# Sampling nine taps: four instead of three of them fetched by index, five instead of six drawn from strips, and the turns half a tile later

## The chip, the cores and the metric

The kernel runs on one core of one Trainium2 chip. Its time is the device time of one execution in microseconds (us); lower is better. The engines are named as in the profile: PE (TensorE matmul), PEld (its weight loads), DVE (VectorE), ACT (ScalarE), POOL (GpSimd) and SP (SyncE, which here only starts transfers).

## The reference

The input x has 32 images of 32 channels, 32 x 32 pixels, in float32. Four layers follow one another, each added to its input and each fed a normalised copy of it. The last layer is the one that the change touches:

```
x = x + L0(gn(x))      # 8 x 8 patches, each with the convolution of one of 8 experts
x = x + L1(gn(x))      # 3 x 3 convolution with weights mixed per image
x = x + L2(gn(x))      # each pixel replaced by the nearest of 512 codes
x = x + L3(gn(x))      # deformable 3 x 3 convolution

# L3: each pixel has nine taps; each tap has a place (px, py) of its own
off = einsum('nchw,oc->nohw', inputs, w_grid) + b_grid
sampled = bilinear_sample(inputs, px, py)      # zero outside of the picture
out = conv(sampled, w_conv, strides=(3, 3))
```

## The kernel before

The images are worked on in eight groups of four (4 images x 32 channels fill the 128 partitions). The first three layers and the places of the taps of a group make its front, in the stages row0 to row3 and y (layer 0), features, pool, mix, conv1 (layer 1), norm2, scores, spell, pick (layer 2), norm3, rows and near (places). Layer 3 of a group is cut into 32 tiles (8 strips of 128 pixels for each of 4 images), each tile N into two halves d = 0 and 1, numbered J = 2N + d. All engines run the halves of one group between the stages of the front of the next groups: a table, PLACE, says how many halves follow each stage (25 in row0 to y, 10 from features to norm2, 20 in scores, 9 from spell to near). What has no front beside it, the last 78 halves (39 tiles), runs at the end; it is called the tail here. Each engine runs its own list in order and waits for semaphores of the others.

A tile gets its nine taps in two ways.

Six taps come from strips, three in each half. SP spreads the tile's rows z to all partitions (spread_rows); ACT makes the row weights out of them (make_tent: two passes for the distances, one for the clipping); PE multiplies them with the picture (strips, L1316); DVE multiplies the strip by the column weights near (L960); the sum over columns is made by DVE (L974) or, in the stages that ON_POOL names, by POOL with three adds (add_columns, L640, L642, L646).

The other three taps are fetched. POOL starts an indirect transfer for each (fetch, L603): 128 rows of 128 numbers, the four corners of each pixel's place with 32 channels. It is started three tiles ahead, after DVE has weighed the tile that used the buffer before. DVE multiplies by the corner shares (weighted, L968).

Then PE turns the tile: two transposes of the strip sums and four that add up the weighted corners (turn_samples, L1300 and L1303); ACT copies them (copy_samples, L719); PE convolves four tiles at once (convolve, L1285); ACT copies the result (copy_result, L715). In half(J), PE turns tile N - 1 behind the strips of (N, 1), and ACT copies the samples of tile N - 2 at the start of (N, 0).

The column weights of a whole group are made in the near stage: POOL subtracts (subtract), DVE folds (L1260), POOL clips (clip, L634). Corner numbers and shares of the fetched taps are made by DVE in corners, whose scratch tiles are floors, rests, away and place.

## Time and profile before

| what | value |
|---|---|
| time, median of 3 runs | 2036.06 us (2032.15 to 2036.64) |
| profiled execution, its own time | 2032.42 us |
| its span, first to last instruction | 2030.6 us |
| mean granted clock of TensorE | 0.912 of full |
| instructions in the span | 48767 |

An engine's busy share is the sum of its instructions' times over the span. Issue of instructions, waits for semaphores and the starting of transfers are not in it. Times inside the profile count from the first instruction of the span.

### The profile page before, as it was taken

The numbers are of one execution on the slowest core, as the hardware profiler recorded it, in microseconds if no ns is written. First come the engines' busy times: TensorE is split into PE (matmuls) and PEld (weight loads), VectorE is DVE, ScalarE is ACT, GpSimd is POOL, SyncE is SP. The second block draws the span as 40 slices with busy tenths as digits, with TensorE's granted clock in tenths as the row PEclk, the third lists the DMA queues.
The fourth block names the chain that finished last, engine by engine and source line by source line (L and its number), as shares of the span: only waits on it lengthen the run. The fifth ranks groups of instructions, "written<-read, shape, count | busy, mean of one in ns | idle before, by whom it ended". The sixth has DMA issues, their size and how long they took to land.

```text
span 2030.6 us, 48767 instructions
## 1 busy us (share of the span) xinstructions
PE 1654.4 (81%) x18498; PEld 1359.4 (67%) x18498; DVE 1469.3 (72%) x3155; ACT 1198.7 (59%) x1803; POOL 1195.4 (59%) x1578
## 2 busy tenths in 40 slices
PE   0238538988989798988989798888989898997998
PEld 0113337668956686667866687667966787677998
DVE  3137727886779777886779867886779867886776
ACT  0003135766767565766667566665767566665986
POOL 3000026677657756677557766677657765667664
PEclk9865568999989999999989999998989999998999
DMA  7754286568855696469855696558955596224552
GB/s 180 159 125 136 62 198 183 148 171 195 221 162 171 164 204 190 143 169 207 216 152 168 159 222 200 142 159 206 230 151 167 152 218 176 70 76 132 148 145 87
DMA packets 286460, 333.16 MB, mean 164 GB/s; under 512 B 215336, under 2 KB 225576, under 8 KB 282004
## 3 DMA queue, kind: packets, MB, share of 16 engines
q1 hardware_dynamic: 250756, 236.26, 45.0%
q0 software_dynamic: 28048, 80.41, 16.1%
q10 hardware_dynamic: 7424, 13.37, 1.9%
q8 instruction: 149, 2.44, 0.5%
q14 instruction: 83, 0.68, 0.1%
HBM read 256.45 MB, written 60.09 MB: 156 GB/s over the span
## 4 chain that ended last, share of the span: by engine, by line
PE 54%; DVE 13%; POOL 9%; issue 6%; DMA 6%; SPq 5%; DVEq 4%; ACT 2%; ACTq 0%; POOLq 0%
PE bank L1316 29%; PE bank L1415 7%; PE bank L1303 4%; POOL fetched L603 4%; PE bank L1373 3%; PE bank L1400 3%; PE bank L1300 2%; SPq L447 2%; DVE code L1174 2%; PE bank L1285 2%; DVEq L1173 2%; DVE onehot L1181 2%; SPq L429 2%; POOL strip L640 2%; POOL strip L642 1%
## 5 line engine op out<-in xcount | busy, mean ns | idle before, releaser
L603 POOL DMA_INDIRECT fetched<-row_pairs,corner x768 | 744.6, 970 | 524.7 <-DVE weighted L968 338.9
L1316 PE MATMUL bank<-picture,tent 128*128 128x160 f32 x6144 | 959.7, 310 | 2.8 <-issue 2.8
L1316 PEld LDWEIGHTS bank<-picture,tent 128*128 128x128 f32 x6144 | 881.5, 196 | 104.7 <-issue 67.0
L730 ACT ACTIVATE tent<-zs,row_at_sb 128x768 f32<-128x768 f32 x512 | 450.8, 928 | 36.1 <-PE bank L1316 17.7
L960 DVE TENSOR_TENSOR strip<-bank,near 128x480 f32<-128x480 f32 x512 | 333.2, 651 | 191.6 <-PE bank L1316 186.7
L734 ACT ACTIVATE tent<-tent 128x1536 f32<-128x1536 f32 x256 | 380.2, 1485 | 46.8 <-issue 23.8
L1415 PE MATMUL bank<-cb,xs 64*128 64x512 f32 x512 | 225.6, 704 | 26.0 <-DVE code L1174 17.6
L719 ACT COPY samp_t<-bank 96x384 f32<-96x384 f32 x256 | 119.9, 469 | 157.8 <-PE bank L1303 156.1
L1300 PE MATMUL bank<-ident_sb,samp 128*96 128x128 f32 x512 | 103.7, 286 | 123.2 <-ACT fin L715 47.8
L1172 DVE MAX8 top<-bank 128x8 f32<-128x512 f32 x256 | 175.6, 686 | 32.1 <-PE bank L1415 31.3
L974 DVE TENSOR_REDUCE samp<-strip 128x96 f32<-128x480 f32 x274 | 179.0, 653 | 25.7 <-PE bank L1303 0.5
L1174 DVE FIND_INDEX8 code<-top,bank 128x8 uint32<-128x512 f32 x256 | 176.7, 690 | 0.3 <-issue 0.3
L1303 PE MATMUL bank<-ident_sb,weighted 128*96 128x128 f32 x1024 | 164.0, 286 | 0.0
L798 ACT COPY xs<-xn 32x128 f32<-32x128 f32 x256 | 75.6, 295 | 149.6 <-PE bank L1415 131.7
L708 ACT ACTIVATE sd<-ve 128x1 f32<-128x1 f32 x32 | 6.5, 202 | 254.9 <-DVE ve L895 254.9
L1300 PEld LDWEIGHTS bank<-ident_sb,samp 128*96 128x96 f32 x512 | 61.6, 130 | 136.9 <-issue 99.3
L968 DVE TENSOR_TENSOR weighted<-fetched,share 128x384 f32<-128x384 f32 x256 | 147.9, 578 | 0.0
L1415 PEld LDWEIGHTS bank<-cb,xs 64*128 64x128 f32 x512 | 70.4, 207 | 100.4 <-issue 94.8
L640 POOL TENSOR_TENSOR strip<-strip 128x192 f32<-128x192 f32 x238 | 133.2, 560 | 5.7 <-DVE strip L960 0.9
L642 POOL TENSOR_TENSOR strip<-strip 128x96 f32<-128x96 f32 x238 | 119.7, 503 | 18.6
L1303 PEld LDWEIGHTS bank<-ident_sb,weighted 128*96 128x96 f32 x1024 | 124.1, 133 | 0.9
L646 POOL TENSOR_TENSOR samp<-strip 128x96 f32<-128x96 f32 x238 | 102.9, 432 | 35.0 <-POOL strip L642 1.3
(145 smaller groups left out, 1446.3 us busy)
## 6 DMA issues: line engine op xcount, KB each, us to landing
zs<-z_rows SPq DMA_DIRECT2D x256, 384.0 KB
picked_weights<-arena SPq DMA_DIRECT2D x15, 1800.0 KB
arena<-picked_weights SPq DMA_DIRECT2D x24, 720.0 KB
arena<-windows SPq DMA_DIRECT2D x288, 50.0 KB
arena<-xp SPq DMA_DIRECT2D x96, 136.0 KB
fetched<-row_pairs,corner POOLq DMA_INDIRECT x768
slice<-picked_weights SPq DMA_DIRECT2D x16, 720.0 KB
arena<-row_pairs SPq DMA_DIRECT2D x64, 160.0 KB, 5.2
```

What stands on the lines that cost most here:

```text
L603: pool.indirect_dma_start(fetched[:, N % FETCHES, k].rearrange("p q c -> p (q c)"), None, pairs_dram[b % 2], bass.IndirectOffsetOnAxis(ap= ...
L640: pool.tensor_tensor(y[:, :, 0:2], y[:, :, 0:2], y[:, :, 2:4], ALU.add).then_inc(summing, 1)
L730: act.activation(w[:, piece], zs[:, N % SPREADS, :], ACT.Abs, bias=row_at[:, piece:piece + 1])
L734: act.activation(w, w, ACT.Relu, bias=1.0, scale=-1.0).then_inc(tent_ready, 1)
L960: dve.tensor_tensor(y, STRIPS[J % 3][:, 0:DENSE * XW * C].rearrange("p (d c x) -> p d c x", d=DENSE, c=C), w.broadcast_to([128, DENSE, C, ...
L974: dve.tensor_reduce(samp[:, N % 2, PARTK * d:PARTK * (d + 1)], strip[:, J % HELD], AX.X, ALU.add).then_inc(samp_ready, 1)
L1172: dve.max(top[:, i, :], SCORES[n % 2][:, :])
L1174: dve.max_index(code[:, i, :], top[:, i, :], SCORES[n % 2][:, :]).then_inc(score_read, 1)
L1300: pe.transpose(PT[0:PARTK, 128 * r:128 * (r + 1)], samp[:, N % 2, PARTK * r:PARTK * (r + 1)], ident[:])
L1303: m = pe.matmul(PT[0:PARTK, 256:384], weighted[:, N % 2, q].rearrange("p k c -> p (k c)"), ident[:], start=(q == 0), stop=(q == CORNERS - ...
L1316: m = pe.matmul(STRIPS[j % 3][:, XW * C * e:XW * C * (e + 1)], tent[:, N % TENTS, c, DENSE * d + e], picture[:, b % 2, i, c], start=(c == ...
L1415: pe.matmul(SCORES[n % 2][:, :], xs2[half, i // 2, :], cb2[half, :], start=True, stop=True).then_inc(score_done, 1)
```

## The change

Four taps are fetched for every tile, and strips make five: three in the first half, two in the second. Tap 5, the last that strips made, is now fetched. PE's and ACT's turn, copy, convolution and result copy each come one half later, and the samples and the weighted corners get three buffers instead of two. The fold and the clip of the column distances go from DVE and POOL to ACT, as an absolute value and a clipped difference. The scratch of corners moves into q2, a part of the arena that a slice of the next group is loaded over; so SP's load of a slice waits for the corners, and their signal now comes after the shares. The function first_fetched returns 0 for every tile, since FEWER is empty.

```diff
+TURNED = 3
-FETCHED = TAPS - STRUNG
+FETCHED = 4
-        wc = sb("wc", [PARTK, 3, C])
+        wc = sb("wc", [128, 4, C])
+        columns = sb("columns", [128, IMG * TILES, STRUNG])
-        floors = sb("floors", [128, 2, IMG * TILES, FETCHED])
...
+        floors, rests, away = (q2[:, 2 * cut * n:2 * cut * (n + 1)].rearrange("p (a t k) -> p a t k", a=2, k=FETCHED)
+                               for n in range(3))
-        samp = sb("samp", [128, 2, HALVES * PARTK])
+        samp = sb("samp", [128, TURNED, HALVES * PARTK])
-        weighted = sb("weighted", [128, 2, CORNERS, FETCHED, C])
+        weighted = sb("weighted", [128, TURNED, CORNERS, FETCHED, C])
+        FEWER = ()
+        def first_fetched(N):
+            return 1 if stage_of(HALVES * N) in FEWER else 0
+        def strung(N):
+            return TAPS - FETCHED + first_fetched(N)
+        def in_half(J):
+            N, d = divmod(J, HALVES)
+            return DENSE if d == 0 else strung(N) - DENSE
...
 # SP, spread_rows
-                sp.dma_start(zs[:, N % SPREADS, :],
-                             bass.AP(src.tensor, src.offset + STRUNG * 128 * n, [[0, 128], [1, STRUNG * 128]])
+                sp.dma_start(zs[:, N % SPREADS, 0:128 * strung(N)],
+                             bass.AP(src.tensor, src.offset + STRUNG * 128 * n, [[0, 128], [1, 128 * strung(N)]])
 # SP, load_slice
                     sp.wait_ge(rows_out, 16 * k)
+                    sp.wait_ge(corner_ready, k)
 # POOL
-            def clip(g):
-                e = near[:, g % 2].rearrange("p i t d x -> p (i t d) x")
-                pool.wait_ge(folded, g + 1)
-                pool.tensor_scalar(e, e, 1.0, 0.0, ALU.add, ALU.max).then_inc(near_ready, 1)
             def add_columns(J):
                 N, d = divmod(J, HALVES)
-                y = strip[:, J % HELD]
+                n = C * in_half(J)
+                y = strip[:, J % HELD, 0:n]
...
-                if N >= 2:
-                    pool.wait_ge(samp_turned, N - 1)
+                if N >= TURNED:
+                    pool.wait_ge(samp_turned, N - TURNED + 1)
...
             def half(J):
                 N, d = divmod(J, HALVES)
                 if d == 1:
                     fetch(N + FETCHES, 0)
+                    fetch(N + FETCHES, 1)
                 if J > 0 and added_by_pool(J - 1):
                     add_columns(J - 1)
                 if d == 1:
-                    fetch(N + FETCHES, 1)
                     fetch(N + FETCHES, 2)
+                    fetch(N + FETCHES, 3)
 # ACT, half
-                if d == 0 and N > 1:
+                if d == 0 and N % SET == 2 and N > SET:
+                    copy_result(N // SET - 1)
+                if d == 1 and N > 1:
                     copy_samples(N - 2)
-                if d == HALVES - 1 and N % SET == 1 and N > SET:
-                    copy_result(N // SET - 1)
 # ACT, front
-                at("near")
+                at("near", 0, 1)
+                act.wait_ge(away_ready, g + 1)
+                e = near[:, g % 2].rearrange("p i t d x -> p (i t d x)")
+                act.activation(e, e, ACT.Abs)
+                act.drain()
+                act.activation(e, e, ACT.Relu, bias=1.0, scale=-1.0).then_inc(near_ready, 1)
+                at("near", 1)
 # DVE, half
-                dve.tensor_tensor(y, STRIPS[J % 3][:, 0:DENSE * XW * C].rearrange("p (d c x) -> p d c x", d=DENSE, c=C),
-                                  w.broadcast_to([128, DENSE, C, XW]), ALU.mult).then_inc(strip_read, 1)
+                dve.tensor_tensor(y.rearrange("p (d c) x -> p d c x", d=many),
+                                  STRIPS[J % 3][:, 0:many * XW * C].rearrange("p (d c x) -> p d c x", d=many, c=C),
+                                  w.broadcast_to([128, many, C, XW]), ALU.mult).then_inc(strip_read, 1)
...
+                    dve.wait_ge(fetched_in[N % FETCHES], 16 * fetched_by(N))
+                    if N >= TURNED:
+                        dve.wait_ge(samp_turned, N - TURNED + 1)
 # DVE, corners
-                m.then_inc(corner_ready, 1)
                 dve.drain()
                 for x in range(2):
                     for y in range(2):
...
-                        dve.tensor_tensor(share[:, g % 2, :, x, y], across, down, ALU.mult)
+                        m = dve.tensor_tensor(share[:, g % 2, :, x, y], across, down, ALU.mult)
+                m.then_inc(corner_ready, 1)
 # DVE, prepare and front
+                dve.memset(PT[:, 0:384], 0.0)
-                dve.wait_ge(away_ready, g + 1)
-                e = near[:, g % 2].rearrange("p i t d x -> p (i t) d x")
-                dve.scalar_tensor_tensor(out=e, in0=e, scalar=-1.0, in1=e, op0=ALU.mult, op1=ALU.min).then_inc(folded, 1)
 # PE, strips
-                for e in range(DENSE):
+                for e in range(in_half(j)):
 # PE, half
                 strips(N, d)
-                if d == 0 and N % SET == 1 and N > SET:
+                if d == 1 and N % SET == 1 and N > SET:
                     convolve(N // SET - 1)
-                if d == HALVES - 1 and N > 0:
-                    turn_samples(N - 1)
+                if d == 0 and N > 1:
+                    turn_samples(N - 2)
```

## Rows read from the trace of the kernel before

**Rows 1.** The page: busy time of each engine, us (share of the span).

```profile
PE 1654.4 (81%) x18498; PEld 1359.4 (67%) x18498; DVE 1469.3 (72%) x3155; ACT 1198.7 (59%) x1803; POOL 1195.4 (59%) x1578
```

**Rows 2.** Groups of instructions by line: busy us, mean ns | idle before.

```profile
L1316 PE MATMUL bank<-picture,tent 128*128 128x160 f32 x6144 | 959.7, 310 | 2.8 <-issue 2.8
...
L730 ACT ACTIVATE tent<-zs,row_at_sb 128x768 f32<-128x768 f32 x512 | 450.8, 928 | 36.1 <-PE bank L1316 17.7
...
L960 DVE TENSOR_TENSOR strip<-bank,near 128x480 f32<-128x480 f32 x512 | 333.2, 651 | 191.6 <-PE bank L1316 186.7
...
L968 DVE TENSOR_TENSOR weighted<-fetched,share 128x384 f32<-128x384 f32 x256 | 147.9, 578 | 0.0
...
L634 POOL TENSOR_SCALAR near<-near 128x960 f32<-128x960 f32 x8 | 27.4, 3422 | 4.3 <-DVE near L1260 4.3
```

**Rows 3.** Stages: us, busy PE, PEld, DVE, ACT, POOL; clock, DMA; sums over six groups.

```profile
sum 394.30, PE 376.67 PEld 356.54 DVE 285.12 ACT 278.75 POOL 237.66; mean PE 62.78 PEld 59.42 DVE 47.52 ACT 46.46 POOL 39.61
...
sum 256.70, PE 200.90 PEld 154.10 DVE 178.63 ACT 136.39 POOL 139.00; mean PE 33.48 PEld 25.68 DVE 29.77 ACT 22.73 POOL 23.17
...
sum 490.80, PE 458.02 PEld 327.79 DVE 454.56 ACT 357.55 POOL 353.21; mean PE 76.34 PEld 54.63 DVE 75.76 ACT 59.59 POOL 58.87
...
1134.70:1173.50 38.80, 28.86 (x370) 26.86 (x366) 26.00 (x56) 20.25 (x28) 32.14 (x41) 0.92 0.77 194
...
sum 230.60, PE 175.04 PEld 163.46 DVE 155.95 ACT 119.33 POOL 190.36; mean PE 29.17 PEld 27.24 DVE 25.99 ACT 19.89 POOL 31.73
...
1864.70:2015.80 151.10, 151.10 (x1298) 147.38 (x1298) 109.01 (x181) 134.85 (x157) 100.91 (x107) 0.99 0.47 135
```

**Rows 4.** The same view, one stretch of six groups.

```profile
488.21:1863.64 1375.43, 1211.82 (x13734) 1003.07 (x13733) 1073.27 (x2294) 894.16 (x1348) 923.10 (x1235) 0.95 0.67 173
```

**Rows 5.** POOL in order of time: start, us, what [idle before].

```profile
488.21 0.96 POOL L603 DMA_INDIRECT fetched<-row_pairs,corner  x1 [0.25 <-issue]
...
512.59 0.94 POOL L603 DMA_INDIRECT fetched<-row_pairs,corner  x1 [0.30 <-issue]
...
1051.50 0.98 POOL L603 DMA_INDIRECT fetched<-row_pairs,corner  x1 [7.58 <-DVE weighted L968]
...
1863.64 0.96 POOL L603 DMA_INDIRECT fetched<-row_pairs,corner  x1 [0.25 <-issue]
...
1904.87 0.94 POOL L603 DMA_INDIRECT fetched<-row_pairs,corner  x1 [0.30 <-issue]
...
2012.66 0.95 POOL L603 DMA_INDIRECT fetched<-row_pairs,corner  x1 [0.30 <-issue]
```

**Rows 6.** POOL in order of time, near the end of a group.

```profile
1149.34 0.94 POOL L603 DMA_INDIRECT fetched<-row_pairs,corner  x1 [0.30 <-issue]
1150.30 0.54 POOL L640 TENSOR_TENSOR strip<-strip 128x192 f32<-128x192 f32 x1
1150.92 0.58 POOL L642 TENSOR_TENSOR strip<-strip 128x96 f32<-128x96 f32 x1
1151.65 0.43 POOL L646 TENSOR_TENSOR samp<-strip 128x96 f32<-128x96 f32 x1
1152.29 0.96 POOL L603 DMA_INDIRECT fetched<-row_pairs,corner  x1 [0.21 <-issue]
```

**Rows 7.** PE in order of time, tail.

```profile
1899.15 3.42 PE L1316 MATMUL bank<-picture,tent 128*128 128x160 f32 x24
...
1915.81 3.42 PE L1316 MATMUL bank<-picture,tent 128*128 128x160 f32 x24
```

**Rows 8.** ACT in order of time, second norm.

```profile
1043.67 1.25 ACT L798 COPY xs<-xn 32x128 f32<-32x128 f32 x4 [1.89 <-DVE xn L906]
...
1044.95 0.27 ACT L715 COPY fin<-bank 128x128 f32<-128x128 f32 x1
```

**Rows 9.** DVE in order of time, a row stage and the end.

```profile
519.79 0.55 DVE L968 TENSOR_TENSOR weighted<-fetched,share 128x384 f32<-128x384 f32 x1
...
2022.09 0.55 DVE L968 TENSOR_TENSOR weighted<-fetched,share 128x384 f32<-128x384 f32 x1
```

More of the change, by code:

```diff
@@ L308, in build, with stage_of, fetched_by @@
             ON_POOL[name] = (0, 1)
-        def added_by_pool(J):
-            if J >= LEFT:
-                return False
-            reached = (J + SHIFT) % (HALVES * GROUP_TILES) - SHIFT
-            name = [name for name, (lo, hi) in PLACE.items() if lo <= reached < hi][0]
-            return J % HALVES in ON_POOL.get(name, ())
+        def stage_of(J):
+            if J >= LEFT:
+                return "tail"
+            reached = (J + SHIFT) % (HALVES * GROUP_TILES) - SHIFT
+            return [name for name, (lo, hi) in PLACE.items() if lo <= reached < hi][0]
+        def added_by_pool(J):
+            return J % HALVES in ON_POOL.get(stage_of(J), ())
+        FEWER = ()
[6 more added lines that the diff above has]
+            return DENSE if d == 0 else strung(N) - DENSE
+        def fetched_by(N):
+            return sum(FETCHED - first_fetched(M) for M in range(N % FETCHES, N + 1, FETCHES))
         POOL_SUMS = [0]
@@ L592, in fetch @@
                 t, i = divmod(n, IMG)
-                if n == 0 and k == 0:
+                if n == 0 and k == first_fetched(N):
                     pool.wait_ge(corner_ready, b + 1)
@@ L687, in _ @@
                 subtract(g)
-                at("near", 0, 2)
-                clip(g)
-                at("near", 2)
+                at("near")
                 if g == 0:
@@ L957, in half @@
                         dve.drain()
[L958 to L969 removed]
+                many = in_half(J)
@@ new lines, in half @@
+                y = strip[:, J % HELD, 0:C * many]
+                w = near[:, b % 2, i, t, DENSE * d:DENSE * d + many].unsqueeze(2)
+                dve.tensor_tensor(y.rearrange("p (d c) x -> p d c x", d=many),
+                                  STRIPS[J % 3][:, 0:many * XW * C].rearrange("p (d c x) -> p d c x", d=many, c=C),
+                                  w.broadcast_to([128, many, C, XW]), ALU.mult).then_inc(strip_read, 1)
+                if d == 0:
+                    at, k = FETCHED * (TILES * i + t), first_fetched(N)
+                    w = share[:, b % 2, at + k:at + FETCHED].rearrange("p k x y -> p k (x y)").unsqueeze(3)
+                    dve.wait_ge(fetched_in[N % FETCHES], 16 * fetched_by(N))
+                    if N >= TURNED:
+                        dve.wait_ge(samp_turned, N - TURNED + 1)
+                    dve.tensor_tensor(weighted[:, N % TURNED, :, k:].rearrange("p q k c -> p k q c"),
+                                      fetched[:, N % FETCHES, k:],
+                                      w.broadcast_to([128, FETCHED - k, CORNERS, C]), ALU.mult).then_inc(weighed, 1)
@@ L1248, in front @@
                 dve.drain()
-                dve.scalar_tensor_tensor(out=px, in0=u, scalar=-float(BLK), in1=px, op0=ALU.mult, op1=ALU.add
+                dve.scalar_tensor_tensor(out=columns[:], in0=u, scalar=-float(BLK), in1=px, op0=ALU.mult, op1=ALU.add
                                          ).then_inc(columns_ready, 1)
@@ L1255, in front @@
                 at("rows")
-                corners(g, every[:, :, :, STRUNG:TAPS])
-                at("near", 0, 1)
-                dve.wait_ge(away_ready, g + 1)
-                e = near[:, g % 2].rearrange("p i t d x -> p (i t d) x")
-                dve.scalar_tensor_tensor(out=e, in0=e, scalar=-1.0, in1=e, op0=ALU.mult, op1=ALU.min).then_inc(folded, 1)
-                at("near", 1)
+                corners(g, every[:, :, :, TAPS - FETCHED:])
+                at("near")
             normalise(0)
@@ L1497 @@
 LOADS = 16 * (11 + IMG)
[L1498 removed]
+LOADS_LATER = 16 * (IMG + 5 + 4)
 def constants():
```

70 lines of the change are left out of this document (33 added, 37 removed).

## The prediction, made before the change was run

> **What bounds the kernel now.** I read the page first: PE is busy for 81% of the span, POOL for 59% [rows 1], which makes PE look like the bound and POOL idle. The groups of instructions then give prices [rows 2], the table by stage shows where which engine is full [rows 3], and the order of time on POOL and PE shows what a busy share hides. A group of images takes 229.2 us: six of them lie between POOL's fetch at 488.21 and the one six groups later at 1863.64 [rows 4, 5]. By stage [rows 3], a sum over six divided by six: in the row stages PE is busy 62.8 of 65.7 us; from features to the second norm (43 us) nothing is full; in the score stage PE (76.3 of 81.8) and DVE (75.8) are level; from spell to near (38.4 us) POOL has 31.7 busy, the most of all. In the tail PE is busy for all of 151.1 us.
>
> POOL's busy time leaves something out. Each fetch runs 0.94 us, and before the next there stand 0.30 us of issue [rows 5], also where nothing is waited for, so a fetch occupies POOL for 1.25 us. A block of three adds takes 1.99 us from its first add to the next fetch, 0.46 us of it gaps (0.02, 0.08, 0.15, 0.21) [rows 6]. In the tail three fetches take 3.75 of the 4.17 us that PE gives a tile (16.66 us for four tiles) [rows 7]: POOL is already at 90% there.
>
> **What the change removes.** PE: a tile has 24 of the strip instructions (6144 over 256 tiles) and loses 4, at 959.7/6144 = 0.156 us each: 0.62 us a tile, 160 us in all if PE set every end [rows 2]. ACT's two tent steps and the copies of z to all partitions shrink by up to a sixth; the z copy loses 64 KB a tile (128 partitions by 128 floats) and the added fetch brings 64 KB (128 rows of 128 floats), so DMA load is level. DVE's product and sum of the second half have 320 instead of 480 elements, between two thirds and all of 0.65 us, and its weighting has 512 instead of 384: between 0.58 us [rows 2] and four thirds of it. I take these as cancelling; DVE and ACT have less to do per tile than POOL below. POOL loses clip, 27.4 us for eight [rows 2], and a third of the elements of the adds of second halves: 64, 32 and 32 fewer. From the first add to the third of a block 96 fewer elements cost 0.11 us less [rows 6], which gives 0.15; proportional time would give 0.5. I take 0.2, nearer to the row's slope.
>
> **What it adds.** One fetch a tile on POOL: 256 at 1.25 us, 320 us. That is twice what PE saves, so the question is where POOL has room.
>
> *Front, 488.21 to 1863.64 (192 tiles).* POOL's busy time is 923.1 us [rows 4]. With the change: 192 more fetches at 0.96 [rows 6] are 184.3, less 6 x 3.42 = 20.5 for clip, less 90 x 0.2 = 18 for the fifteen second-half add blocks of each group: 1068.9. Gaps: the 75 tiles of the row stages, without adds on POOL, 4 x 0.30 = 1.2; the 30 tiles with one block 0.3 + 0.46 + 0.3 + 0.3 = 1.36; the 87 with two 0.3 + 0.46 + 0.3 + 0.46 = 1.52; some 6 us for other POOL work: 269. POOL therefore needs 1338 us, against 1375.4 that the stretch takes. By the same count (0.90, 1.06 and 1.22 us of gaps a tile) it needs 923 + 212 now, and idles 240 us, 40 a group. After the change 6.2 us a group would be left. Stage by stage POOL needs about 66 us in the rows (now 65.7), 35 from features on (now 42.8 for the stretch), 82 in the scores (now 81.8), 39 from spell on (now 38.4): level or above in three, so PE's saving there is not paid out. Only from features to the second norm can POOL catch up, and only what its lag allows: it may not start tile N+3 before DVE has weighed N.
>
> POOL's half now issues two fetches, adds, and two more, so the add stands one fetch later; that is in the gaps above. The later turn sets the lag. It now stands behind three half tiles of strips instead of two, so POOL may finish half a tile later before PE stops, about 2 us; the third buffers of samples and weighted keep DVE from waiting for it. What moves with it: ACT's copy of the samples now comes in the second half. Where that half falls behind the second norm, ACT first waits for xn and stages four pieces: until 1044.92 [rows 8]. PE's convolution waits for that copy, with the next strips behind it; before it was the turn that waited there, for the result copy that ended at 1045.22, so one wait takes the other's place and I count no gain. I take 41 us for that stretch and a POOL lag of 2 to 4 us brought into it: 41 - 35 - 3 = 3 us of POOL idle, and 2 us elsewhere (starts of stages): 5 us a group, 30 in all. The bounds are 0 (lag always covers) and 9 (now 42.8 - 35 = 8 and nothing caught up). The fetch at 1863.64 then comes at 488.2 + 1338 + 30 = 1856, 7 us earlier (0 and 9: 1826 and 1880).
>
> *Tail.* From there 36 tiles are fetched at 4 x 1.25 = 5.00 us: 180 us, so the last fetch ends at 2036; now it ends at 2013.61 [rows 5], after 150. PE needs 4.17 - 0.62 = 3.55 us a tile and waits at each turn. Then the last fetch lands, DVE weighs (0.7), and the end follows as now: from 2022.64 [rows 9] to 2030.6, 8.0 us. The landing is not shown; 0 to 6.2 us, since at 519.79 DVE weighed, without a wait, what had been fetched by 513.53 [rows 5, 9]. I take 4. End: 2036 + 4 + 0.7 + 8.0 = 2049, 18 us above the span of 2030.6.
>
> *The rest, at nothing.* ACT's fold and clip of the distances are two passes of 960 elements, about 1.1 us each by 0.93 us for 768 [rows 2]; it waits for POOL's subtraction there, and tents, result and sample copies are queued behind. The cover: from that subtraction POOL needs some 8 us (four fetches, two blocks) to the add that PE's turn waits for. Without it 2 to 5 us a group. DVE sheds the fold. Corner scratch in q2 makes SP's load of a slice wait for the corners, which are done before the near stage ends; the same signal now comes after the shares, four products later, a row stage before its first fetch. The extra weight load and the cleared bank come before the first convolution of all, which waits for its picked weights. SP's copies of z still wait for ACT's tents, two tiles ahead of their use.
>
> **Skill, beside the trace.** The Trainium skill, "DMA: Bandwidth & Descriptors", section on the anatomy of a software-generated DMA, puts the fixed cost on completion and calls descriptor generation small. The trace differs for POOL's time: 0.94 us busy per issue. By the page a fourth fetch would be nearly free; that is the rival C. For the add blocks, "GPSIMD Engine Reference", section 3.1, gives about 2.6 cycles an element at 1.2 GHz; as an estimate by that page, 0.28 instead of 0.2 us, and a sum 7 us lower.
>
> **Rivals.** A, faster: POOL is never starved in the front. Its idle falls from 40 us a group to below 1.3 (the break-even is 2: 12 us over six groups), because lag carries over the one slack stretch. At zero the end is 2049 - 30 = 2019; if the shorter adds save 0.5 us as well, 27 less: 1992. For it: the later turn. Against: the 7.58 us that POOL waits behind the second norm now [rows 5].
> B, no change: 1.3 to 2.7 us idle a group; front's gain and tail's loss cancel.
> C: the fourth fetch does not occupy POOL, and PE's 0.62 us counts in 75 row tiles and 39 tail tiles: 2032 - 71 = 1961. Against: the 0.30 us and 0.94 us at every fetch, everywhere.
> D, slower still: PE, idle 1.45 of 5.00 us a tile in the tail, is granted 1.2 instead of 2.4 GHz. A tile then needs up to 7.1 us; over half the tail (18 tiles at 2.1) +38, 2087. Against: from spell to near PE is busy 29.2 of 38.4 us, and the granted clock is still 0.92 in one such stretch [rows 3].
> E, slower: nothing is caught up, 9 us a group: 2049 + 24 = 2073.
>
> **The numbers.** The profiled execution took 2032.4 us, 1.8 more than its span; it lies 3.6 below the median of 2036.06 (0.2%, which is also what separates a change from none here: 4 us). 18 us on the median: 2054. Chances: forecast (2040 to 2068) 0.50; D or E beyond that 0.15; B 0.13; A 0.18; C 0.04. Faster 0.22, same 0.13, slower 0.65. The range runs from 2020 (most of A's zero-idle case) to 2088 (D).
>
> **What would show it.** In the tail, POOL's fetches 1.25 us apart without waits, PE's turn waiting for weighted, four tiles in 20.0 us; in the front POOL idle of some 5 us a group, its row stages near 66 us, the second norm's convolution waiting for the sample copy. Wrong: fetches closer than 1.25 us, PE still full in the tail, or a front much shorter than 1368 us.

## The result, and the profile after

The changed kernel takes 2098.34 us (median of 10 runs, 2092.37 to 2118.72) beside 2036.03 us for the kernel before (10 runs): a ratio of 1.0328, interval 1.0291 to 1.0364. It is slower, as forecast, but by 62 us and not by 18; the forecast's range ended at 2088.

Its profiled execution has a span of 2100.5 us, 70 more than the 2030.6 of before. POOL's fetches cut it into three parts, as in the prediction: the start up to the fetch that stood at 488.21 [rows 5], the six groups from there, and the end from the fetch six groups later.

| | start | six groups | from there to the end |
|---|---|---|---|
| before | 488.2 | 1375.4 | 167.0 |
| forecast | 488.2 | 1368 | 193 |
| after | 499.1 | 1406.5 | 195.0 |
| after less before | +10.9 | +31.1 | +28.0 |

The third part is near the forecast one; the first two are where it went wrong. The page of the changed kernel, its engines and three groups of instructions (busy, mean ns | idle before, and what ended it; lines are those of the changed kernel, strips L1343, turns L1325 and L1329, convolution L1309; in the kernels with copies moved the same lines stand 14 or 16 lower):

```profile
PE 1605.6 (76%) x17474; PEld 1257.0 (60%) x17474; DVE 1432.5 (68%) x3148; ACT 1108.0 (53%) x1819; POOL 1406.6 (67%) x1827
...
L623 POOL DMA_INDIRECT fetched<-row_pairs,corner x1024 | 1002.6, 979 | 398.1 <-issue 308.9
...
L992 DVE TENSOR_TENSOR weighted<-fetched,share 128x512 f32<-128x512 f32 x256 | 188.0, 734 | 101.7 <-DMA fetched<-row_pairs,corner 101.6
...
L1309 PE MATMUL bank<-samp_t,wc 96*32 96x128 f32 (+2 forms) x1536 | 82.7, 315 | 59.3 <-ACT samp_t L734 59.3
```

PE is busy for 49 us less and ends at 76% of a longer span; POOL went from 59% to 67% [rows 1]. The last row is new: before PE's convolution PE was idle for 0.6 us in the kernel before, now for 59.3, waiting for ACT's sample copy. In part it takes the place of other waits. Over the six groups PE waited 57.9 us for ACT's copies before the change (turns for result copies 41.4, turns for sample copies 16.5) and 85.3 after it (convolution 50.5, turns 23.3 and 11.5). The stages, as in [rows 3] (sums over six groups; rows, features to second norm, scores, spell to near):

```profile
sum 422.00, PE 361.88 PEld 333.07 DVE 266.55 ACT 272.19 POOL 318.79; mean PE 60.31 PEld 55.51 DVE 44.42 ACT 45.36 POOL 53.13
...
sum 287.70, PE 208.31 PEld 150.59 DVE 185.33 ACT 124.77 POOL 206.57; mean PE 34.72 PEld 25.10 DVE 30.89 ACT 20.80 POOL 34.43
...
sum 501.90, PE 442.95 PEld 299.51 DVE 456.99 ACT 336.57 POOL 389.24; mean PE 73.82 PEld 49.92 DVE 76.17 ACT 56.10 POOL 64.87
...
sum 193.20, PE 157.19 PEld 141.67 DVE 137.27 ACT 89.88 POOL 160.11; mean PE 26.20 PEld 23.61 DVE 22.88 ACT 14.98 POOL 26.69
```

Divided by six: rows 70.3 us, features to second norm 48.0, scores 83.7, spell to near 32.2. Before it was 65.7, 42.8, 81.8 and 38.4; the forecast was 66, 41, 82 and 39. The stages are cut at PE's strips, and POOL's work lags behind them, so what one stage shows too little another shows too much: spell to near is 7 us under its forecast, the rows are 4 over theirs and the stretch from features to the second norm 7. Only the whole group, 234 us instead of 228, can be held against the forecast, and POOL's own waits tell where POOL stood still.

POOL over the whole six groups, first the windows view (span, then busy PE, PEld, DVE, ACT, POOL; clock, DMA share), then POOL's waits (total us, times, longest), after:

```profile
499.06:1905.51 1406.45, 1172.70 (x12965) 926.88 (x12964) 1043.56 (x2284) 826.45 (x1359) 1077.40 (x1421) 0.91 0.68 168
```

```profile
POOL fetched L623 <- issue: 222.0, 715, 2.9
POOL fetched L623 <- DVE weighted L992: 49.7, 25, 8.1
```

and the waits before, over the stretch of [rows 4]:

```profile
POOL fetched L603 <- DVE weighted L968: 256.2, 119, 8.9
POOL fetched L603 <- issue: 137.6, 441, 3.8
```

POOL's slack of before is nearly used up: of 256 us of waiting for weighted 50 are left. A fetch has 0.30 us ahead of it in any case, so the idle time proper is 49.7 - 25 x 0.30 = 42 us, 7.0 a group, where 5 were forecast. The other 1364 us are POOL's need: 1338 were forecast. By stage, 4.9 of the 7.0 us stand between features and the second norm, where 3 were forecast, and 2.1 elsewhere, where 2 were.

The tail. POOL, then DVE, in order of time, and the stretch as a window:

```profile
1905.51 0.96 POOL L623 DMA_INDIRECT fetched<-row_pairs,corner  x1 [0.15 <-issue]
...
2086.75 0.95 POOL L623 DMA_INDIRECT fetched<-row_pairs,corner  x1 [0.30 <-issue]
2088.01 0.95 POOL L623 DMA_INDIRECT fetched<-row_pairs,corner  x1 [0.30 <-issue]
```

```profile
2090.51 0.69 DVE L992 TENSOR_TENSOR weighted<-fetched,share 128x512 f32<-128x512 f32 x1 [2.01 <-DMA fetched<-row_pairs,corner]
```

```profile
1905.50:2089.00 183.50, 148.34 (x1198) 136.42 (x1198) 103.86 (x186) 118.89 (x158) 139.88 (x144) 0.97 0.41 112
```

36 tiles in 183.5 us are 5.10 a tile (forecast 5.00), the fetches stand 1.26 us apart, PE is idle for a fifth of the time and its granted clock stays at 0.97. What PE waits for is not its turn, as the prediction had it, but mostly its next strips, 32 us in 21 waits, which wait for DVE's product (L983); DVE stands behind the weighing there, and that behind the fetch. The last weighing starts 1.55 us after the last fetch ends at 2088.96.

Now the second norm, the place where the prediction let one wait take another's place. One group of the kernel before, ACT's root, PE and DVE:

```profile
1041.59 0.20 ACT L708 ACTIVATE sd<-ve 128x1 f32<-128x1 f32 x1 [5.07 <-DVE ve L895]
...
1045.36 0.64 PE L1300 MATMUL bank<-ident_sb,samp 128*96 128x128 f32 x2 [4.03 <-ACT fin L715]
...
1050.09 0.66 DVE L960 TENSOR_TENSOR strip<-bank,near 128x480 f32<-128x480 f32 x1 [5.13 <-PE bank L1316]
1050.66 0.55 DVE L968 TENSOR_TENSOR weighted<-fetched,share 128x384 f32<-128x384 f32 x1
```

The same place of the changed kernel: ACT,

```profile
1055.76 0.20 ACT L723 ACTIVATE sd<-ve 128x1 f32<-128x1 f32 x1 [5.76 <-DVE ve L916]
1057.85 1.25 ACT L813 COPY xs<-xn 32x128 f32<-32x128 f32 x4 [1.88 <-DVE xn L927]
1059.12 0.48 ACT L734 COPY samp_t<-bank 128x384 f32<-128x384 f32 x1
```

PE,

```profile
1059.66 1.82 PE L1309 MATMUL bank<-samp_t,wc 96*32 96x128 f32 x24 [4.70 <-ACT samp_t L734]
```

DVE, and then POOL:

```profile
1065.01 0.66 DVE L983 TENSOR_TENSOR strip<-bank,near 128x480 f32<-128x480 f32 x1 [6.22 <-PE bank L1343]
1065.58 0.68 DVE L992 TENSOR_TENSOR weighted<-fetched,share 128x512 f32<-128x512 f32 x1
```

```profile
1066.55 0.97 POOL L623 DMA_INDIRECT fetched<-row_pairs,corner  x1 [2.51 <-DVE weighted L992]
```

Read it as a chain. The sample copy needs nothing from the norm, but stands behind its root on ACT, which waits 5.76 us for DVE's variance, and behind the staging of xn. The convolution waits for the copy with the next twelve strips behind it on PE, DVE waits 6.22 us for those strips and weighs only then, and POOL may not fetch before that. POOL stands still for 2.5 us here and for up to 8.1 in other groups. The chain of before has the same shape, with the turn and the result copy in the place of the convolution and the sample copy. PE waited 4.03 us there and waits 4.70 now; from the root to the weighing 9.07 us passed and 9.82 pass now (means of six groups: 8.9 and 9.8). So one wait did take the other's place, and is a little longer.

### The profile page after: what moved, and what is told of

Same layout as the page of the kernel before. It is cut to its first block, busy times and chain, and to the rows that moved or that the text cites. A ratio compares the mean times of both kernels' runs of the same rounds, so it can differ in the third digit from the quotient of the medians.

```text
span 2100.5 us, 46998 instructions
## 1 busy us (share of the span) xinstructions
PE 1605.6 (76%) x17474; PEld 1257.0 (60%) x17474; DVE 1432.5 (68%) x3148; ACT 1108.0 (53%) x1819; POOL 1406.6 (67%) x1827
## 4 chain that ended last, share of the span: by engine, by line
PE 28%; POOL 22%; DVE 15%; issue 11%; DMA 9%; DVEq 5%; SPq 5%; ACT 3%; ACTq 1%; POOLq 0%
POOL fetched L623 16%; PE bank L1343 12%; PE bank L1442 5%; SPq L466 3%; PE bank L1427 3%; DVE code L1199 3%; DVEq L1198 2%; DMA y_patches<-yc 2%; DVE onehot L1206 2%; PE bank L1329 2%; POOL strip L656 2%; PE bank L1400 2%; DVE top L1197 2%; POOL samp L662 2%; POOL strip L658 2%
## 5 line engine op out<-in xcount | busy, mean ns | idle before, releaser
L623 POOL DMA_INDIRECT fetched<-row_pairs,corner x1024 | 1002.6, 979 | 398.1 <-issue 308.9
L1343 PE MATMUL bank<-picture,tent 128*128 128x160 f32 x5120 | 872.1, 325 | 39.1 <-DVE strip L983 31.9
L1343 PEld LDWEIGHTS bank<-picture,tent 128*128 128x128 f32 x5120 | 788.1, 208 | 150.7 <-issue 114.6
L745 ACT ACTIVATE tent<-zs,row_at_sb 128x640 f32<-128x640 f32 x512 | 394.6, 818 | 75.4 <-PE bank L1343 50.8
L983 DVE TENSOR_TENSOR strip<-bank,near 128x480 f32<-128x480 f32 (+1 forms) x512 | 288.7, 566 | 207.8 <-PE bank L1343 198.1
L749 ACT ACTIVATE tent<-tent 128x1280 f32<-128x1280 f32 x256 | 325.4, 1271 | 21.8 <-issue 1.5
L992 DVE TENSOR_TENSOR weighted<-fetched,share 128x512 f32<-128x512 f32 x256 | 188.0, 734 | 101.7 <-DMA fetched<-row_pairs,corner 101.6
L734 ACT COPY samp_t<-bank 128x384 f32<-128x384 f32 x256 | 120.8, 472 | 196.9 <-PE bank L1329 172.6
L1325 PE MATMUL bank<-ident_sb,samp 128*96 128x128 f32 (+1 forms) x512 | 106.3, 292 | 93.5 <-ACT fin L730 27.7
L999 DVE TENSOR_REDUCE samp<-strip 128x96 f32<-128x480 f32 (+1 forms) x274 | 153.7, 561 | 25.3 <-issue 0.4
L1329 PE MATMUL bank<-ident_sb,weighted 128*128 128x128 f32 x1024 | 165.4, 287 | 0.0
L1329 PEld LDWEIGHTS bank<-ident_sb,weighted 128*128 128x128 f32 x1024 | 131.1, 151 | 1.2
L1309 PE MATMUL bank<-samp_t,wc 96*32 96x128 f32 (+2 forms) x1536 | 82.7, 315 | 59.3 <-ACT samp_t L734 59.3
L1325 PEld LDWEIGHTS bank<-ident_sb,samp 128*96 128x96 f32 (+1 forms) x512 | 61.3, 127 | 106.2 <-issue 75.5
```

Source lines behind the costliest of these rows:

```text
L623: pool.indirect_dma_start(fetched[:, N % FETCHES, k].rearrange("p q c -> p (q c)"), None, pairs_dram[b % 2], bass.IndirectOffsetOnAxis(ap= ...
L745: act.activation(w[:, piece], zs[:, N % SPREADS, 0:128 * strung(N)], ACT.Abs, bias=row_at[:, piece:piece + 1])
L749: act.activation(w, w, ACT.Relu, bias=1.0, scale=-1.0).then_inc(tent_ready, 1)
L983: dve.tensor_tensor(y.rearrange("p (d c) x -> p d c x", d=many), STRIPS[J % 3][:, 0:many * XW * C].rearrange("p (d c x) -> p d c x", d=man ...
L992: dve.tensor_tensor(weighted[:, N % TURNED, :, k:].rearrange("p q k c -> p k q c"), fetched[:, N % FETCHES, k:], w.broadcast_to([128, FETC ...
L1325: pe.transpose(PT[0:rows, 128 * r:128 * (r + 1)], samp[:, N % TURNED, PARTK * r:PARTK * r + rows], ident[:])
```

## The experiments

Two theories. Theory 1 is the prediction's: POOL's time for the fourth fetch makes the loss, in the front as in the tail. Theory 2: the later turn makes much of it, since it changes which copies on ACT stand behind a norm; with POOL nearly full, each such wait is lost for good. The last two groups of runs name theories of their own. Kernels of different calls are compared by their ratios to the kernel before; a difference of 0.001 is 2.0 us. By the ratio the change costs 67 us, by the two medians 62, and between the two profiled executions 70. This table gives for each run the ratio and the three parts of its profiled execution, cut as above at the first fetch of the same two tiles. The parts are those of a single execution, which lies up to 6 us off the kernel's median, and 8 below it for three_all, 11 above it for three_old_turn and 14 above it for no_fourth_old_turn. With three fetches in the tail alone, three of the tail's tiles are fetched inside the six groups, which takes off 3 x 1.26 = 3.8 us there; beyond that, kernels that differ in the tail alone still differ by 2 to 9 us in the six groups, so smaller differences between parts say little.

| kernel | median | ratio to before | start | six groups | end |
|---|---|---|---|---|---|
| after | 2098.34 | 1.0328 [1.0291, 1.0364] | 499.1 | 1406.5 | 195.0 |
| old_turn | 2129.04 | 1.0469 [1.0406, 1.0532] | 499.5 | 1435.6 | 195.7 |
| three_all | 2045.57 | 1.0069 [1.0040, 1.0099] | 484.4 | 1387.7 | 163.7 |
| three_in_tail | 2065.72 | 1.0176 [1.0113, 1.0239] | 496.3 | 1400.4 | 164.8 |
| no_fourth_fetch | 2010.47 | 0.9887 [0.9858, 0.9917] | 488.2 | 1373.2 | 149.6 |
| copies_first | 2072.31 | 1.0182 [1.0148, 1.0217] | 493.4 | 1383.5 | 194.2 |
| three_copies_first | 2019.09 | 0.9925 [0.9898, 0.9951] | 484.8 | 1368.8 | 163.9 |
| three_old_turn | 2020.92 | 0.9940 [0.9914, 0.9966] | 489.4 | 1375.3 | 165.4 |
| no_fourth_old_turn | 1990.67 | 0.9748 [0.9712, 0.9784] | 487.1 | 1363.7 | 151.9 |
| pool_copy_first | 2091.11 | 1.0303 [1.0260, 1.0347] | 495.1 | 1404.5 | 195.5 |
| norm2_copy_first | 2080.16 | 1.0254 [1.0221, 1.0286] | 493.1 | 1386.3 | 195.6 |
| near_adds_on_dve | 2039.57 | 1.0062 [1.0022, 1.0101] | 484.0 | 1359.0 | 194.5 |
| copies_first_three_in_tail | 2033.21 | 1.0026 [0.9990, 1.0063] | 493.9 | 1370.7 | 163.9 |
| near_adds_three_in_tail | 2012.34 | 0.9910 [0.9880, 0.9941] | 482.3 | 1362.3 | 165.9 |
| three_old_copies_first | 1970.94 | 0.9715 [0.9667, 0.9762] | 476.2 | 1330.8 | 165.3 |

### The parts of the change apart

**old_turn**: turns and copies back in the halves where they stood, all else as changed. On ACT (the turns on PE alike):

```
-                if d == 0 and N % SET == 2 and N > SET:
+                if d == 0 and N > 1:
+                    copy_samples(N - 2)
+                if d == 1 and N % SET == 1 and N > SET:
                     copy_result(N // SET - 1)
-                if d == 1 and N > 1:
-                    copy_samples(N - 2)
```

> The changed kernel with PE's turn and convolution and ACT's two copies back in the halves of before; four fetches, three buffers and the fold on ACT stay. Theory 1 (POOL's throughput sets the front, wherever the turn stands): as the changed kernel, 2098 us, within 10 either way, or slower, since POOL may lag half a tile less. Theory 2 (the later turn itself delays the front: the result copy now stands behind the first norm of layer 1 on ACT, the convolution behind the copy after the second norm; the stretch from features to norm2 grew from 42.8 to 48.0 us): that stretch back to about 43 us in each of seven groups, 2098 - 35 = 2063 us.

Slower still, by 0.014 or 29 us: with four fetches the later turn helps, and theory 2's 2063 is refuted in this form. The view of waits over its six groups shows why (PE, total us, times, longest):

```profile
PE bank L1325 <- issue: 99.8, 42, 5.8
PE bank L1325 <- ACT fin L730: 55.0, 16, 5.1
PE bank L1325 <- POOL samp L662: 29.7, 7, 4.9
```

The turn itself (L1325) waits. The profile puts its longest entry on issue, but each of those 42 waits ends 0.10 us after POOL's third add, which the turn needs: half a tile earlier, it comes too soon for a POOL that has fallen behind.

**three_all** (three fetches in every stage, the later turn kept), **three_old_turn** (three fetches and the old turn: what is left of the change are the fold, the clip, the buffers and the corner scratch), by the kernel's own switch:

```
-        FEWER = ()
+        FEWER = ("row0", "row1", "row2", "row3", "y", "features", "pool", "mix", "conv1", "norm2", "scores", "spell", "pick", "norm3", "rows", "near", "tail")
```

> The changed kernel with three fetches and six strips for every tile, as before the change; later turn, three buffers and the fold on ACT stay. Theory 1: POOL has its 320 us back and loses clip, the front is at or below that of before: 2010 to 2036 us. Theory 2: the stretch from features to norm2 stays 5 us longer in each of seven groups: 2036 + 35 = 2071 us, less what clip gives back in the near stage (at most 24), so 2047 to 2071.

> The kernel before in all but the fold and clip on ACT, the corner scratch and signal, and the third buffers: three fetches, six strips, turns at the old place. If clip on POOL set the near stage (POOL was bound there), 3.4 us in each of seven groups come back: 2036 - 24 = 2012 us. If ACT's wait for POOL's subtraction takes its place, 2036 within 8. Against the run with three fetches and the later turn (2045.6) it gives the later turn's own cost.

three_old_turn is 12 us faster than before (9 above the number expected): the edits costed at nothing, together with the clip that POOL sheds, cost nothing. three_all is 26 us slower than that (1.0069 - 0.9940): with three fetches the later turn is a loss, and theory 1, which has no such term, fails there. Theory 2's place is not it either: from features to the second norm three_all takes 43.9 us, hardly more than the 43.4 of three_old_turn, while its rows take 72.5 instead of 66.0 and spell to near 32.7 instead of 37.6.

**no_fourth_fetch** and **no_fourth_old_turn**: the first of the four fetches is not issued from the fourth tile on, and the tap is weighed from what the buffer holds; with the later and the old turn (one line of the edit is shown; unfetched(N) is 1 from there on).

```
-                if N >= ALL or k < first_fetched(N):
+                if N >= ALL or k < unfetched(N):
```

> The changed kernel without the first of the four fetches from tile 3 on: what an earlier tile left in the buffer is weighed instead, so one tap is left out of the result's meaning; all other work stays. POOL has three fetches a tile and PE ten strip products. Theory 1: PE's saving is paid out in the row stages and the tail: 2036 - 71 = 1965 us, with 10 us either way. Theory 2: the saving is paid out there too, but the stretch from features to norm2 stays at 48 us: 1965 + 35 = 2000 us.

> The run without the fourth fetch (one tap of the result is left out, weighed from an earlier tile's buffer), with the turns at the old place. If the later turn cost that kernel the saving of PE in the row stages (69.2 us a group instead of 65.7 - 8): 2010 - 40 = 1970 us. If the later turn helps as it did with four fetches (2129 against 2098): 2040 us.

The fourth fetch alone costs 0.0441, 90 us, with the later turn, and 0.0721, 147 us, with the old one. Five strips instead of six gain only 37 and 39 us (0.9887 against three_all, 0.9748 against three_old_turn). The prediction had priced PE's saving at 160 us; PE's busy time falls by 77 and 93 between these kernels. Neither expectation hit its number: the fetch cost less than theory 1's 133 us. The parts show where (after less no_fourth_fetch): 45 us in the end, where 36 fetches at 1.26 us are paid in full, 33 in the six groups, whose 192 fetches take 242 us of POOL's time, and 11 in the start. In the front most of it is hidden. The steps from before to after are therefore: edits at nothing -12, later turn +26, one strip product less per strip -37, fourth fetch +90; together +67, the 1.0328.

**three_in_tail**: three fetches in the tail alone (`FEWER = ("tail",)`).

> The changed kernel with three fetches and six strips in the tail alone (39 tiles). Theory 1: POOL's 5.1 us a tile go back to PE's 4.17: 36 x 0.93 = 33 us less, and the end 3 us less, 2098 - 33 = 2065 us; fetches wait for DVE again. Rival (PE's or DVE's wait in the tail has another cause than the number of fetches, as the later turn): four tiles stay at 20 us and the time at 2098.

As theory 1 has it: 0.0152 or 31 us come back, and the end falls from 195.0 to 164.8. The tail's price is POOL's.

### The copies behind the norms

**copies_first**: the result copy of the pool stage and the sample copies at the second and third norm are put ahead of the norms' roots on ACT, and left out of the halves that made them; nothing else.

```
+                copy_early(g, "pool")
                 root(g, 1)
...
+                copy_early(g, "norm2")
                 root(g, 2)
...
+                copy_early(g, "norm3")
                 root(g, 3)
```

> The changed kernel with three copies a group moved ahead on ACT: the result copy of the pool stage ahead of the root of layer 1's norm, the sample copies of norm2 and norm3 ahead of those norms' roots, so that none stands behind a wait for DVE's norm. Four fetches and the later turn stay. Theory 1 (POOL's throughput bounds the front, and PE's waits for these copies only take the place of waits for POOL): 2098 us within 8. Theory 2 (these waits, 71 us of PE's over six groups, are what starves POOL for 76 us): half or more of them comes back, 2028 to 2058 us, and POOL's waits for DVE in the front fall below 40 us.

0.0146 or 30 us come back, between the two expectations: theory 2's wait is real, but not all of the front's loss of 42 us (10.9 in the start, 31.1 in the six groups). Its six groups, as window and as POOL's waits:

```profile
493.39:1876.87 1383.48, 1147.84 (x12966) 910.21 (x12965) 1034.99 (x2284) 828.40 (x1359) 1085.19 (x1421) 0.93 0.70 171
```

```profile
POOL fetched L623 <- issue: 232.7, 741, 4.8
POOL fetched L623 <- DVE weighted L1008: 8.8, 10, 1.8
```

POOL now waits 8.8 us in six groups, and they still take 1383.5: with the waits gone POOL's own work fills the front too. Of the 41 us of waiting that are gone 23 shortened the stretch; the rest stands as 8 us more of busy time and 11 more of issue. The stretch from features to the second norm is at 42.3 us, near the 41 of the forecast.

**pool_copy_first** and **norm2_copy_first** move one copy each:

> The changed kernel with only the result copy of the pool stage ahead of the root of the first norm; the sample copies of the second and third norm stay behind their roots. Theory 1: the result copy at the pool stage is half or more of what the three copies cost (26 us): 2079 to 2087. Theory 2: the sample copy behind the second norm makes the loss, which was taken to replace an equal wait: 2092 to 2100, and POOL's waits for weighted stay near 12 us a group.

> The changed kernel with only the sample copy behind the second norm put ahead of its root; the result copy of the pool stage and the sample copy of the third norm stay where they were. Theory 1: this is the wait that the prediction took to replace an equal one, and it makes most of the 26 us that the three copies together gave back; POOL's waits for weighted fall from 12.7 to below 5 us a group: 2070 to 2082. Theory 2: no single copy does it, because each wait covers the others: 2086 to 2100, and POOL's waits stay above 8 us a group.

The pool stage's result copy gives 0.0025, 5 us, which its interval does not tell from nothing, and the six groups shrink by 2 us. (2091.11 lies between the two bands, 1 us from theory 2's.) The sample copy behind the second norm gives 0.0074, 15 us, within its theory 1's band: half of copies_first by the ratio, and 20 of its 23 us in the six groups of the profiled executions. The intervals of the two ratios leave 5 to 25 us for it, so that it makes most of the gain, as its theory 1 had it, is not shown. The sample copy at the third norm was not run alone. The 12 us a group of waiting that the expectations name were added up by stages, where a wait over a limit counts twice; over the whole stretch it was 49.7 / 6 = 8.3. By waits for weighted, pool_copy_first keeps what the changed kernel had:

```profile
POOL fetched L623 <- DVE weighted L1006: 44.4, 22, 7.9
```

and norm2_copy_first loses more than half:

```profile
POOL fetched L623 <- DVE weighted L1006: 21.0, 20, 3.2
```

The same place of norm2_copy_first, ACT, PE and DVE:

```profile
1043.89 0.48 ACT L734 COPY samp_t<-bank 128x384 f32<-128x384 f32 x1 [2.52 <-PE bank L1343]
...
1048.66 0.20 ACT L723 ACTIVATE sd<-ve 128x1 f32<-128x1 f32 x1 [2.98 <-issue]
```

```profile
1047.79 1.13 PE L1323 MATMUL bank<-samp_t,wc 96*32 96x128 f32 x24
```

```profile
1052.19 0.68 DVE L1006 TENSOR_TENSOR weighted<-fetched,share 128x512 f32<-128x512 f32 x1
```

The copy is done before the root, the convolution runs without a wait, and DVE weighs 3.5 us after the root instead of 9.8. PE's next turn still waits there, 2.9 us for the result copy, as it did before the change [rows 8]; but this wait stands behind the twelve strips that DVE needs, and so it does not hold up the weighing. Over the six groups POOL's idle between features and the second norm falls from 4.9 to 0.3 us a group, and with pool_copy_first it stays at 4.6.

**three_copies_first**: copies_first with three fetches in all stages.

> The same three copies moved ahead, with three fetches and six strips for every tile (later turn, three buffers, fold on ACT). Against the run with three fetches for every tile, 2045.6 us. Theory 2: of the 64 us that PE waited for these copies over six groups, 30 to 50 come back: 1995 to 2015 us, below the kernel before. Theory 1: POOL has slack here, so the copies set PE's end and the time falls as well; but if they are hidden by DVE's norm, on which all wait anyway, it stays within 8 of 2045.

0.0144 or 29 us below three_all, nearly the gain with four fetches, and 4 us above the upper end of the expectation. That the copies hurt only a full POOL, as theory 2 had it, is not borne out. But the two kernels do not lose it in the same place: moving them shortens the stretch from features to the second norm by 5.7 us a group with four fetches (48.0 to 42.3) and by 0.5 with three (43.9 to 43.4).

### POOL's time in the front and in the tail

**near_adds_on_dve**: copies_first, and from spell to near VectorE does the adds of second halves as well.

```
         for name in ("scores", "spell", "pick", "norm3", "rows", "near"):
-            ON_POOL[name] = (0, 1)
+            ON_POOL[name] = (0, 1) if name == "scores" else (0,)
```

> The changed kernel with the three copies ahead of the roots, and from spell to near the adds of second halves on VectorE as well: five blocks of some 1.8 us a group are taken from POOL, 9 us a group. Theory 1: with the copies moved POOL's own time sets the front (230 us a group): it shortens by a good part of 9 us a group, 2072 less 30 to 55, 2017 to 2042. Theory 2: something else sets the front and POOL only fills it: 2062 to 2080.

Another 0.0120 or 24 us (33 between the medians): by the median inside theory 1's band, by the ratio a little less than the 30 that it wants at least. Its six groups:

```profile
484.01:1842.98 1358.97, 1148.36 (x12966) 902.98 (x12965) 1060.06 (x2319) 826.67 (x1363) 1041.50 (x1332) 0.93 0.70 175
```

44 us of POOL's work are gone, and 24.5 of the stretch; the waits for weighted are back at 35.9. So POOL's time was the bound there, and with 44 us less of it the next bound is close.

**copies_first_three_in_tail** and **near_adds_three_in_tail**: the same two with `FEWER = ("tail",)`.

> The changed kernel with the three copies ahead of the roots, and three fetches a tile in the tail alone. Theory 1: the waits of the front and POOL's time in the tail are two separate losses and add up: 2072 less 33, 2034 to 2044. Theory 2: with the copies moved the tail is reached with more lag in hand and the fourth fetch costs less there: 2050 to 2066.

> The changed kernel with the three copies ahead of the roots, the second-half adds from spell to near on VectorE, and three fetches a tile in the tail alone. Theory 1: the three losses (copies behind the norms, POOL's time in the front, POOL's time in the tail) are separate and add up: about 33 below the kernel with near adds on VectorE, 1998 to 2014, below the kernel before. Theory 2: with the front shorter the tail's fetches are covered by lag, and the two overlap: 2018 to 2034.

31 to 32 us each time (0.0156 and 0.0152), as in three_in_tail: the tail's loss and the front's add up. The last one takes 18 us less than the kernel before, 0.9910 [0.9880, 0.9941], with four fetches everywhere but in the tail.

### A version that beats both

**three_old_copies_first**: three fetches, the turn of before, and the copies that then stand behind norms (sample copy of the pool stage, result copies at the second and third norm) ahead of the roots.

> Three fetches, turns and copies in the halves of the kernel before, three buffers, fold and clip on ScalarE, and on ScalarE the sample copy of the pool stage and the result copies of the second and third norm put ahead of the root of the norm. Theory 1: a copy behind a norm costs time only where the later turn waits for it; with the turn of before it changes nothing: 2015 to 2027, as without the copies moved (2020.9). Theory 2: in the kernel before too PE waited there, some 24 us for result copies and 16 for sample copies from features to the second norm over six groups and 16 from spell to near, and half of it or more can be had: 1985 to 2008.

1970.94 us, 0.9715 [0.9667, 0.9762]: faster than both kernels, 46 us (0.0225) below three_old_turn, and 14 us below the lower end of theory 2's band. The copies behind the norms are a loss with the turn of before too; the kernel before itself was not run with its copies moved. In three_old_turn PE's waits over six groups began with

```profile
PE bank L1325 <- ACT fin L730: 49.0, 17, 4.4
```

and with the copies ahead the longest entry is another:

```profile
PE bank L1341 <- POOL samp L662: 38.7, 16, 5.1
```

Against three_copies_first it shows what the later turn still costs with three copies moved, 43 us. PE's waits there still begin with a copy:

```profile
PE bank L1341 <- ACT fin L730: 27.6, 12, 3.2
```

The row stages, later turn first (sums as above; two kernels):

```profile
sum 424.50, PE 382.68 PEld 364.16 DVE 289.80 ACT 296.99 POOL 252.90; mean PE 63.78 PEld 60.69 DVE 48.30 ACT 49.50 POOL 42.15
```

```profile
sum 384.50, PE 375.96 PEld 357.42 DVE 285.60 ACT 278.99 POOL 221.97; mean PE 62.66 PEld 59.57 DVE 47.60 ACT 46.50 POOL 36.99
```

With the old turn PE fills its rows, 62.7 of 64.1 us; with the later one it is idle for 7 of 70.8. Some of that is work that changed stages, as spell to near is 5.9 us a group shorter there. The whole six groups differ by 38 us. What holds PE in those rows, its waits don't settle (they are spread over sample copies, sums, weights' loads and issue), and no run here took it apart.

## Why the prediction was right in direction and wrong in size

**The tail: right, in parts by luck.** 28 us were lost from the fetch six groups on, 25 were forecast, and undoing the fetch there gave back 31 three times over. Fetches 1.26 us apart without a wait, PE idle with its clock up: as put down; only the place of PE's wait was another, its strips and not its turn. Three sizes were off and nearly cancelled: the landing was 1.55 us instead of 4, a tile took 5.10 us instead of 5.00 (3 us over 36), and the end after the last weighing 9.3 instead of 8.0. Rival D (PE at half clock) did not come; rival C (the fetch is free for POOL) is out, as the fourth fetch alone cost 90 us. The Trainium skill, "DMA: Bandwidth & Descriptors", section "Anatomy of one DMA — SWDGE (gpsimd) path", gives about 2.0 us fixed for one transfer, most of it completion. Here the last fetch was in use 1.55 us after its instruction on POOL ended and 2.50 us after it began, so the size agrees; how much of POOL's 0.95 us the page's figure holds, no run shows.

**POOL's need in the front: the term that failed most, by 26 us.** The prediction added up 1338 us of busy time and gaps, and saw the front 7 us shorter; POOL needed 1364. Of the 26, 8.5 are busy time (1077.4 for 1068.9): 768 fetches take 752.8 us, a mean of 980 ns, which is 8 more than the 576 of before (560.2) and 192 at the 0.96 of one undisturbed row make. The rest are gaps: at the start of the scores stands one in each group (four of 2.85 us, one of 2.22, one of 0.96), which the profile puts on issue and the count left out; they make 13 of some 18 us. The count of before could have told: it gave POOL 240 us of idle, and the waits for weighted, less 0.30 us each, are 256.2 - 119 x 0.30 = 220. So with the copies out of the way the front still gains nothing (1383.5 against 1375.4). That POOL's time bounds it then is shown by near_adds_on_dve, where 44 us less of it gave back 24.

**The second norm: seen, and under-sized.** The prediction wrote that the convolution would wait for the sample copy "so one wait takes the other's place and I count no gain", and took 3 us of POOL's idle a group from it. The wait came as described and is hardly longer than the one of before (9.8 us from root to weighing instead of 8.9); POOL's idle there was 4.9. That is 12 us over six groups. The larger part of what POOL loses by waiting was in the sum already: 30 us of idle in the six groups, of which 42 were measured. copies_first takes all but 6 of them away and gives back 30 us in all. What the prediction did not see is that the wait could be had for less: what it costs depends on which strips stand behind it, as norm2_copy_first shows.

**The start: not priced.** The sum began at the fetch at 488.21 as if nothing changed ahead of it. The one group that lies there lost 10.9 us; norm2_copy_first gives back 5.9, copies_first 5.7 and near_adds_on_dve all of it (484.0). No run takes the start apart further.

**The add blocks: about right.** POOL's adds over the changed kernel's six groups, first halves and then second halves (count, then busy us, mean ns of one and idle before):

```profile
L656 POOL TENSOR_TENSOR strip<-strip 128x192 f32<-128x192 f32 x114 | 65.5, 574 | 2.3
L658 POOL TENSOR_TENSOR strip<-strip 128x96 f32<-128x96 f32 x114 | 55.0, 482 | 8.9
L662 POOL TENSOR_TENSOR samp<-strip 128x96 f32<-128x96 f32 x114 | 51.7, 454 | 16.4
L656 POOL TENSOR_TENSOR strip<-strip 128x128 f32<-128x128 f32 x90 | 41.9, 466 | 1.8
L658 POOL TENSOR_TENSOR strip<-strip 128x64 f32<-128x64 f32 x90 | 36.7, 408 | 7.1
L662 POOL TENSOR_TENSOR samp<-strip 128x64 f32<-128x64 f32 x90 | 35.7, 397 | 12.9
```

The three means add up to 1.51 us for a first half and 1.27 for a second, 0.24 less, where 0.2 was taken. The Trainium skill's "GPSIMD Engine Reference", section 3.1, from which the prediction worked out 0.28 us as an estimate, lies as far above that as the 0.2 lies below.

**The rest at nothing: right.** three_old_turn carries the fold, the clip and the buffers and is 12 us faster than before; the single edits were not run apart.

Summed up on the profiled execution: 18 us forecast, 70 measured; of the 52 between, 38 lie in the six groups (26 POOL's need, 12 idle), 11 in the start, 3 in the tail. The idle of 7.0 us a group lies midway between the forecast's 5 and rival E's 9, and far from rival A's 1.3; but E's 2073 us lack POOL's need and the start as well.

## What to carry to other kernels

A copy that needs nothing from a norm still waits for it if it stands behind the norm's root in the list of an engine that works in order. Before a step is moved by half a period, list what each new place has ahead of it and what is queued behind the engine that waits: the same norm held up the weighing for 9.8 us with the copy behind the root and for 3.5 with the copy ahead. When a change leaves an engine no slack, count that engine's need from its total (stretch less waits), not from a clean block: 2% of undercounted need was more than the whole expected gain. And undo a change part by part: here the later turn helped the four-fetch kernel by 29 us and cost the three-fetch kernel 26, and the largest gain (46 us) came from moving the copies behind norms in a kernel with the old turn and three fetches, which was no part of the change.

## What the runs showed that was not expected

The last indirect fetch was in use 1.55 us after its instruction on POOL ended, and 1.48 to 1.66 us after it in the eight kernels whose last weighing waits for it; before only a bound of 6.2 us could be read. The same instruction on POOL or DVE takes longer in some places: DVE's weighting has a median of 681 ns and a longest of 2840 over six groups, a POOL fetch 0.95 us or, in places, over 1.3. No run here took apart what it shares with whom.
